# Patch embedding and last normalisation: units taken by twos over two PSUM banks, patches on four row groups

**Trace summary.** One profiled execution on the slowest core, in us unless ns is written; L12 is line 12 of the kernel. 1 busy time (PEld: TensorE's weight loads), 2 busy tenths in 40 slices (PEclk: granted clock), 3 DMA queues, 4 the chain that ended last, 5 costly groups with the idle time before them and its releaser, 6 DMA issues.

```text
span 3900.4 us, 95853 instructions
## 1 busy us (share of the span) xinstructions
PE 3699.5 (95%) x30726; PEld 2421.7 (62%) x30726; DVE 2585.5 (66%) x5501; ACT 2222.9 (57%) x4879; POOL 823.4 (21%) x1358
## 2 busy tenths in 40 slices
PE   8799999895999998989999999999999999999998
PEld 3366666533666664347777777777677777767765
DVE  2399999726999995256666666666566666666563
ACT  3366666563666665645555555555555555555554
POOL 0155555404555552210000000000000000000000
PEclk9799999997999999989999999999999999999999
DMA  1000000000000000000000000000000000000000
GB/s 55 1 1 0 0 0 0 0 1 1 0 0 0 0 0 1 1 1 3 3 4 3 3 3 4 3 3 3 5 3 3 3 3 4 3 3 3 4 3 4
DMA packets 28213, 13.21 MB, mean 3 GB/s; under 512 B 27728, under 2 KB 27792, under 8 KB 27920
## 3 DMA queue, kind: packets, MB, share of 16 engines
q1 hardware_dynamic: 28112, 11.92, 1.2%
HBM read 5.42 MB, written 6.49 MB: 3 GB/s over the span
## 4 chain that ended last, share of the span: by engine, by line
PE 55%; DVE 1%; issue 0%; ACT 0%; DVEq 0%; ACTq 0%
PE gl_ps L1338 15%; PE gl_ps L1328 10%; PE gl_ps L1313 8%; PE gl_ps L1329 7%; PE gl_ps L1394 2%; PE gl_ps L1389 1%; PE gl_ps L1387 1%; PE gl_ps L1388 1%; PE gl_ps L1362 1%; PE gl_ps L1402 1%; PE gl_ps L1372 1%; PE gl_ps L1367 1%; PE gl_ps L1360 1%; PE gl_ps L1319 1%; PE gl_ps L1378 1%; PE gl_ps L1397 1%
## 5 line engine op out<-in xcount | busy, mean ns | idle before, releaser
L1562 DVE TENSOR_REDUCE gl_mp<-gl_ps 128x1 f32<-128x396 f32 x1728 | 945.1, 566 | 702.0 <-PE gl_ps L1313 695.3
L1467 ACT ACTIVATE gl_p<-gl_ps 128x352 f32<-128x352 f32 (+1 forms) x1800 | 823.0, 462 | 573.9 <-PE gl_ps L1329 531.5
L1328 PE MATMUL gl_ps<-gl_qh,yhl 128*128 128x352 f32 (+1 forms) x1800 | 708.6, 394 | 4.7 <-issue 3.0
L1338 PE MATMUL gl_ps<-gl_p,yn 128*64 128x352 f32 x3456 | 606.6, 472 | 0.0
L1329 PE MATMUL gl_ps<-gl_ql,yhl 128*128 128x352 f32 (+1 forms) x1800 | 582.7, 324 | 0.0
L1313 PE MATMUL gl_ps<-yhl,gl_qpre 128*128 128x396 f32 x1728 | 566.1, 349 | 3.0 <-DVE gl_mp L1562 2.3
L954 POOL TENSOR_TENSOR att_t<-att_t,att_m 128x392 f32<-128x392 f32 x512 | 429.5, 844 | 258.9 <-DVE att_m L863 258.8
L1328 PEld LDWEIGHTS gl_ps<-gl_qh,yhl 128*128 128x128 f32 (+1 forms) x1800 | 340.1, 189 | 228.2 <-issue 197.1
L1689 POOL COPY gl_xc<-XA 128x352 f32 (+1 forms) x72 | 34.7, 483 | 1741.7 <-PE gl_ps L1362 1741.7
L763 ACT ACTIVATE att_e<-att_t 128x392 f32<-128x392 f32 x512 | 271.0, 530 | 191.9 <-POOL att_t L954 191.9
L867 DVE RECIPROCAL att_rden<-att_ps_o 128x196 f32<-128x196 f32 x256 | 351.5, 1373 | 10.5 <-PE att_ps_o L652 10.5
(11 more groups left out here) (263 smaller groups left out, 5515.4 us busy)
## 6 DMA issues: line engine op xcount, KB each, us to landing
out<-gl_res SPq DMA_DIRECT2D x72, 64.0 KB, 1.7
WE<-packed SPq DMA_DIRECT2D x1, 2731.5 KB, 9.1
out<-gl_res SPq DMA_DIRECT2D x72, 24.0 KB, 1.4
XA<-patches SPq DMA_DIRECT2D x1, 1176.0 KB, 18.2
WG<-packed SPq DMA_DIRECT2D x1, 930.5 KB, 11.9
XA<-patches SPq DMA_DIRECT2D x1, 392.0 KB, 13.2
txt_tok<-text SPq DMA_DIRECT2D x1, 64.0 KB, 3.2
```

The source lines that it names most:

```text
L1328: mm(o, y[:, 128 * k:128 * k + r], qh[:, :], start=True, stop=False)
L1338: mm(ps_o[64 * (k % 2):64 * (k % 2) + 64, 0:QC], v, p[k % RING][0:r, :], start=k < 2, stop=k >= KT - 3).then_inc(pe_pv, 1)
L1467: a_(p[k % RING][0:r, :], ps_s[k % 2][0:r, 0:QC], ACT.Exp).then_inc(act_p, 1)
L1562: v.tensor_reduce(mp[:, k:k + 1], ps_m[k % 2][:, 0:NC], AXX, ALU.max).then_inc(dve_mx, 1)
```

**Old kernel.**

| | value |
|---|---|
| time, median of 3 runs (lowest to highest) | 3905.26 us (3902.57 to 3906.31) |
| the profiled execution: time, span | 3902.26 us, 3900.4 us |
| busy share of the span: TensorE, VectorE, ScalarE, GpSimd | 95%, 66%, 57%, 21% |
| embedding phase, first matmul to last output | from 25.7 to 130.3 us |
| in 40 to 120 us: TensorE, VectorE, ScalarE busy | 80.0, 25.4, 39.7 us; granted clock 1.00 |
| norm phase, first matmul to last GpSimd result | from 1618.2 to 1685.8 us |
| in 1650 to 1690 us: TensorE, VectorE, ScalarE busy | 27.6, 12.6, 26.5 us; granted clock 0.93 |
| in 1690 to 1705 us, behind the norm phase | TensorE busy 11.3 us; granted clock 0.50 |
| ScalarE copy or exponential out of PSUM: 352, 396 columns | 462, 492 ns |

**Task.**

```python
h = jax.lax.conv_general_dilated(x, pe_w, (4, 4), 'VALID', dimension_numbers=('NCHW', 'OIHW', 'NCHW'))
h = h + pe_b[None, :, None, None]
t = h.reshape(B, C, H * W).transpose(0, 2, 1)
t = _layernorm(t, pe_ng, pe_nb)
...
h = jnp.concatenate([h, _L0_txt_ref(...)], axis=1)
h = h + _L0_attn_ref(_layernorm(h, axis=-1), ...)
```

**Modification.** The patches are stored on 128 partitions, with units 0 to 3 of every four on row groups 0 to 3, and the embedding weights are repeated on the four row groups. One step now takes two units (784 or 792 columns): two matmuls into two neighbouring PSUM banks, then one ScalarE or VectorE instruction over both banks. The rings are two deep, and the variance of the norm phase has one pair of banks. The loops of the embedding are unrolled, and the order of the stages in a step is new. Cut to its core:

```diff
-    ("pe_w", 128, 32), ("pe_b", 128, 1), ("pe_g", 128, 1), ("pe_nb", 128, 1),
+    ("pe_w", 128, 128), ("pe_b", 128, 1), ("pe_g", 128, 1), ("pe_nb", 128, 1),
...
-    patches = np.ascontiguousarray(windows_first(a)).reshape(32, UNITS * UTOK)
+    patches = windows_first(a).reshape(32, UNITS // 4, 4, UTOK).transpose(2, 0, 1, 3).reshape(128, UNITS // 4 * UTOK)
+    patches = np.ascontiguousarray(patches)
...
-            first, n_cols = STRIPS * UTOK, UNITS * UTOK
-            sp.dma_start(keep["XN"][0:32, 0:first], patches[:, 0:first]).then_inc(arrived[0], 16)
-            sp.dma_start(keep["XN"][0:32, first:n_cols], patches[:, first:n_cols]).then_inc(arrived[1], 16)
+            first, n_cols = UTOK, UNITS // 4 * UTOK
+            sp.dma_start(keep["XN"][:, 0:first], patches[:, 0:first]).then_inc(arrived[0], 16)
+            sp.dma_start(keep["XN"][:, first:n_cols], patches[:, first:n_cols]).then_inc(arrived[1], 16)
...
-    DEPTH, LAG = 4, 3
+    X, XN, peT, peb, eps = keep["X"], keep["XN"], keep["peT"], keep["peb"], keep["eps"]
+    TWOS = UNITS // 2
+    RING = 2
...
-        buf = lambda n: [ctx.enter_context(nc.sbuf_tensor(f"emb_{n}{i}", [128, UTOK], fp32)) for i in range(DEPTH)]
+        buf = lambda n: [ctx.enter_context(nc.sbuf_tensor(f"emb_{n}{i}", [128, 2 * UTOK], fp32)) for i in range(RING)]
         sq, ln, rs, t = buf("sq"), buf("ln"), buf("rs"), buf("t")
-        eps = keep["eps"]
-        bank = lambda n: [ctx.enter_context(nc.psum_tensor(f"emb_{n}{i}", [128, 512], fp32)) for i in range(DEPTH)]
-        xc, var = bank("xc"), bank("var")
+        banks = lambda n: [ctx.enter_context(nc.psum_tensor(f"emb_{n}{i}", [128, 1024], fp32)) for i in range(RING)]
+        xc, var = banks("xc"), banks("var")
+        both = lambda ap: ap.rearrange("p (h c) -> p h c", h=2)
+        seen = lambda ap: both(ap)[:, :, 0:UTOK]
         block = ctx.enter_context(nc.Block())
...
+            def embed(s):
+                if s >= RING:
+                    pe.wait_ge(dve_t, s - RING + 1)
+                for h in range(2):
+                    j, r = divmod(2 * s + h, 4)
+                    rows = slice(32 * r, 32 * r + 32)
+                    last = nc.tensor.matmul(xc[s % RING][:, 512 * h:512 * h + UTOK], peT[rows, :], XN[rows, j * UTOK:j * UTOK + UTOK], start=True, stop=True)
+                last.then_inc(pe_xc, 1)
+
+            def variance(s):
+                pe.wait_ge(act_sq, s + 1)
+                if s >= RING:
+                    pe.wait_ge(act_ln, s - RING + 1)
+                for h in range(2):
+                    last = nc.tensor.matmul(var[s % RING][:, 512 * h:512 * h + UTOK], w("mean2"), sq[s % RING][:, UTOK * h:UTOK * h + UTOK], start=True, stop=True)
+                last.then_inc(pe_var, 1)
...
-            steps(pe, [(0, embed), (1, variance)], lambda: pe.wait_ge(arrived[1], 16))
+            for s in range(TWOS + 1):
+                if s == RING:
+                    pe.wait_ge(arrived[1], 16)
+                if s < TWOS:
+                    embed(s)
+                if s >= 1:
+                    variance(s - 1)
...
+            def squares(s):
+                act.wait_ge(pe_xc, s + 1)
+                if s >= RING:
+                    act.wait_ge(pe_var, s - RING + 1)
+                nc.scalar.activation(both(sq[s % RING][:, :]), seen(xc[s % RING][:, :]), ACT.Square, bias=peb[:, :]).then_inc(act_sq, 1)
+
+            def logarithm(s):
+                act.wait_ge(pe_var, s + 1)
+                nc.scalar.activation(both(ln[s % RING][:, :]), seen(var[s % RING][:, :]), ACT.Ln, bias=eps[:, :]).then_inc(act_ln, 1)
+
+            def inverse(s):
+                act.wait_ge(act_ln, s + 1)
+                if s >= RING:
+                    act.wait_ge(dve_t, s - RING + 1)
+                nc.scalar.activation(rs[s % RING][:, :], ln[s % RING][:, :], ACT.Exp, scale=-0.5).then_inc(act_rs, 1)
...
-            steps(act, [(0, squares), (1, logarithm), (2, inverse)])
+            for s in range(TWOS + 1):
+                if s < TWOS:
+                    squares(s)
+                if s >= 1:
+                    logarithm(s - 1)
+                    inverse(s - 1)
...
+            def normalised(s):
+                dve.wait_ge(act_rs, s + 1)
+                if s >= RING:
+                    dve.wait_ge(dve_x, s - RING + 1)
+                nc.vector.scalar_tensor_tensor(both(t[s % RING][:, :]), seen(xc[s % RING][:, :]), peb[:, :], both(rs[s % RING][:, :]), ALU.add, ALU.mult).then_inc(dve_t, 1)
+
+            def gain(s):
+                dve.wait_ge(dve_t, s + 1)
+                nc.vector.tensor_scalar(X[:, unit_at(2 * s):unit_at(2 * s) + 2 * UTOK], t[s % RING][:, :], w("pe_g"), w("pe_nb"), ALU.mult, ALU.add).then_inc(dve_x, 1)
+
+            for s in range(TWOS + 1):
+                if s < TWOS:
+                    normalised(s)
+                if s >= 1:
+                    gain(s - 1)
...
-    PIECES, KT = PAIRS * NCH, -(-TOK // 128)
-    BANKS, QUAD = 4, 4
-    ROWS_FROM, ROWS_EVERY = NCH + 4, 2
+    TWOS, PER, KT = PAIRS * NCH // 2, NCH // 2, -(-TOK // 128)
+    RING, QUAD = 2, 4
+    ROWS_FROM = PER + 2
...
-        two = lambda n: [ctx.enter_context(nc.sbuf_tensor(f"nrm_{n}{i}", [128, NC], fp32)) for i in range(2)]
-        sq, ln, rs = two("sq"), two("ln"), two("rs")
-        bank = lambda n, k: [ctx.enter_context(nc.psum_tensor(f"nrm_{n}{i}", [128, 512], fp32)) for i in range(k)]
-        px, pv, pt = bank("px", BANKS), bank("pv", 2), bank("pt", 2)
+        buf = lambda n: [ctx.enter_context(nc.sbuf_tensor(f"nrm_{n}{i}", [128, 2 * NC], fp32)) for i in range(RING)]
+        sq, ln, rs = buf("sq"), buf("ln"), buf("rs")
+        px = [ctx.enter_context(nc.psum_tensor(f"nrm_px{i}", [128, 1024], fp32)) for i in range(RING)]
+        pv = ctx.enter_context(nc.psum_tensor("nrm_pv", [128, 1024], fp32))
+        pt = [ctx.enter_context(nc.psum_tensor(f"nrm_pt{i}", [128, 512], fp32)) for i in range(2)]
+        both = lambda ap: ap.rearrange("p (h c) -> p h c", h=2)
+        seen = lambda ap: both(ap)[:, :, 0:NC]
...
             def rotate(s):
-                if s >= BANKS:
-                    pe.wait_ge(dve_y, s - BANKS + 1)
-                nc.tensor.matmul(px[s % BANKS][:, 0:NC], w("rot2"), X[:, cols(s)], start=True, stop=True).then_inc(pe_rot, 1)
+                if s >= RING:
+                    pe.wait_ge(dve_y, s - RING + 1)
+                for h in range(2):
+                    last = nc.tensor.matmul(px[s % RING][:, 512 * h:512 * h + NC], w("rot2"), X[:, cols(s, h)], start=True, stop=True)
+                last.then_inc(pe_rot, 1)
 
             def variance(s):
                 pe.wait_ge(act_sq, s + 1)
-                if s >= 2:
-                    pe.wait_ge(act_ln, s - 1)
-                nc.tensor.matmul(pv[s % 2][:, 0:NC], w("mean2"), sq[s % 2][:, :], start=True, stop=True).then_inc(pe_var, 1)
+                if s >= 1:
+                    pe.wait_ge(act_ln, s)
+                for h in range(2):
+                    last = nc.tensor.matmul(pv[:, 512 * h:512 * h + NC], w("mean2"), sq[s % RING][:, NC * h:NC * h + NC], start=True, stop=True)
+                last.then_inc(pe_var, 1)
...
-            for s in range(PIECES + 1):
-                if s < PIECES:
+            for s in range(TWOS + 1):
+                if s < TWOS:
                     rotate(s)
+                if rows_group(s) is not None:
+                    rows_of_y(rows_group(s))
                 if s >= 1:
                     variance(s - 1)
-                if rows_group(s) is not None:
-                    rows_of_y(rows_group(s))
...
-                if s >= 2:
-                    act.wait_ge(pe_var, s - 1)
-                a_(sq[s % 2][:, :], px[s % BANKS][:, 0:NC], ACT.Square).then_inc(act_sq, 1)
+                if s >= RING:
+                    act.wait_ge(pe_var, s - RING + 1)
+                a_(both(sq[s % RING][:, :]), seen(px[s % RING][:, :]), ACT.Square).then_inc(act_sq, 1)
 
             def logarithm(s):
                 act.wait_ge(pe_var, s + 1)
-                a_(ln[s % 2][:, :], pv[s % 2][:, 0:NC], ACT.Ln, bias=keep["eps"][:, :]).then_inc(act_ln, 1)
+                a_(both(ln[s % RING][:, :]), seen(pv[:, :]), ACT.Ln, bias=keep["eps"][:, :]).then_inc(act_ln, 1)
 
             def inverse(s):
                 act.wait_ge(act_ln, s + 1)
-                if s >= 2:
-                    act.wait_ge(dve_y, s - 1)
-                a_(rs[s % 2][:, :], ln[s % 2][:, :], ACT.Exp, scale=-0.5).then_inc(act_rs, 1)
+                if s >= RING:
+                    act.wait_ge(dve_y, s - RING + 1)
+                a_(rs[s % RING][:, :], ln[s % RING][:, :], ACT.Exp, scale=-0.5).then_inc(act_rs, 1)
...
             def scaled(s):
                 dve.wait_ge(act_rs, s + 1)
-                nc.vector.tensor_tensor(Y[:, cols(s)], px[s % BANKS][:, 0:NC], rs[s % 2][:, :], ALU.mult).then_inc(dve_y, 1)
```

(76 more changed lines are left out.)

**Forecast.** The prediction took the two-deep rings to make every step one serial chain: 32 us more in the embedding, 28 in the norm phase and some 3 for turned tiles, summed as about 61 us, giving 3966 us, range 3936 to 4018.

**After the run.** The kernel now needs 1.4% more time.

The kernel became slower: 3962.49 us (median of 4 runs, 3957.63 to 3964.49) against 3905.78 us for the kernel before in the same comparison (4 runs). The ratio is 1.0145, with a 95% interval of 1.0133 to 1.0158.

A forecast was written before the change was run, and what follows sets the result against it.

The forecast's parts named there:

- this chain: Both phases: with two-deep rings every step is one serial chain from variance through logarithm, exponential and multiplication to the next TensorE instruction.
- The sum: Both changed phases together: losses in embedding and norm phase add to about 61 us, giving 3966 us.
- turned tiles: Norm phase: the turned tiles now lie on the serial chain too, costing some 3 us.
- The embedding term: Embedding phase: a step of two units takes about 8.4 us against 6.42, 32 us more over 16 steps.
- The chain from variance to the next embedding: Embedding, one step of two units: variance, logarithm, exponential and multiplication in series take 5.7 to 5.9 us.
- the embedding matmuls themselves: Embedding, one step of two units: the matmuls add 3.2 us without overlap on different row groups, 2.3 with.
- the step of 8.4 us: Embedding: serial chain plus embedding matmuls for two units, about 8.4 us against 6.42 before.
- the prediction's other case: Embedding phase: it speeds up instead, and the kernel takes about 3920 us; no separate chance given.
- The norm term: Norm phase: a step takes 5.75 us against 4.02, 28 us more over 16 steps, plus some 3 us for tiles.
- the prediction's chain: Norm phase: variances 1.65 us, logarithm to multiplication 2.7, rotations 1.4, in series; 28 us more over 16 steps.
- the fall of the clock: Norm phase: longer gaps bring TensorE to the slower rate, some 45 us more, about 4010 us; three chances in ten.
- The way to a faster kernel: Both phases: the two-deep ring holds nobody up, ScalarE sets the pace, TensorE at full rate, about 3860 us; faster 0.04.

**Why the prediction was right.**

**The main cause.** In both phases the next embedding or rotation needs a ring entry that the multiplication of two steps ago frees, and that multiplication waits for the exponential, the logarithm and the variance of its own step, and this variance stands directly ahead of it in TensorE's order. So a step is one chain, and TensorE stands still for 2.9 us in each. The embedding phase grew by 8.4 us through it and the norm phase by 52.9, of which 29.1 are the chain and 23.8 the clock that fell with these gaps (how this split was measured stands below). With the variance moved directly behind its own embedding or rotation on TensorE, logarithm and exponential directly behind their own square on ScalarE, and rings, widths and instructions as they are in the changed kernel, the time was 3889.6 us: 1.0145 times the kernel before became 0.9966, a difference of some 70 us (0.0179 times 3902 us). And a ring of two put alone into the kernel before, which takes its pieces one by one, made it 92 us slower (3902.3 to 3994.5), through chain and clock together. The prediction named this chain, and the kernel came out at 3962.5 us where it said 3966. The mechanism was right; that the number came so close was luck, as the next paragraphs show.

**The sum was right, its parts were not.** It had 32 us for the embedding, and 31 us for the norm phase with its turned tiles (63 us together, which it wrote down as about 61). Measured were 8.4 and 52.9 us. Two errors of opposite sign, 24 and 22 us, cancelled by luck.

**The embedding term was too large by 24 us.** The chain from variance to the next embedding was put at 5.7 to 5.9 us and measured 5.95. What was sized wrong most is the embedding matmuls themselves, put at 2.3 us with overlap and 3.2 without, and at about 2.5 in the step of 8.4 us. Two units on different row groups took 1.60 us at the slow rate: as long as one unit alone in the kernel before, so the passes of one ran beside those of the other. That is 0.85 us a step (8.4 against 7.55), 14 us over 16 steps. With all of them on one row group the same stretch took 2.91 us, and the phase 20.7 us more. This is what the Trainium skill says on its page TensorE: Matmul & The Clock Gate, section "Why this matters for your kernels": matmuls with a small contraction, placed on distinct row groups, run concurrently. This case's trace agrees, with 2.91 us against 1.60 for two units. A smaller part comes from the clock: some steps ran partly at the faster rate (6.84 us at the least against 7.55; the mean is 7.17), which is some 6 us over 16 steps. So the prediction's other case, that the embedding speeds up (3920 us), came true in part. The last 4 us are the two ends of the phase, which a count of 16 steps leaves out.

**The norm term was too small by 22 us.** With TensorE kept busy in its gaps by extra matmuls, the phase took 96.7 us, 29.1 more than before (steps with turned tiles took 6.29 us, as long as the changed kernel's own at the faster clock, so the extra matmuls cost nothing by themselves); the prediction's chain was 28 us, and 3 for the turned tiles. What it left out of the likeliest case is the clock. It named the fall of the clock with three chances in ten and put it at 45 us. It happened in part: the granted clock was 0.77, and cost 23.8 us (120.5 less 96.7). TensorE's gaps in this phase were 1.1 us at most before, most of them 0.4, and 2.9 us after. The Trainium skill, on the same page and in the same section, advises against long idle gaps between bursts of matmuls because they bring the clock down. The gaps here are slightly shorter than those it warns of, and the norm phase lost clock all the same: 0.77 in gaps of 2.9 us, 1.00 where they were filled to 0.9. The embedding does not follow it: without a gap it ran at half rate before, and with gaps of 2.9 us some of its matmuls ran at the faster one.

**The way to a faster kernel** that the prediction named was that the two-deep ring holds nobody up, with 3860 us. The ring did hold TensorE up in 14 of 16 steps of each phase. With the order changed it held TensorE up in none, and the kernel went to 3889.6 us; the embedding took 88.0 us there against 104.6 before, the norm phase 72.0 against 67.6. So taking units by twos with row groups pays in the embedding once the order fits. Of its 16.6 us some 12 are there at the slow rate (5.67 us for two units against 6.42), and the rest goes with the matmuls that ran at the faster one; what the width and what the row groups bring in this order was not separated. In the norm phase a step of two pieces took 4.22 us against 4.02 before, and it brings nothing.

**What to carry to other kernels.**

Double width paid for with half the ring is a trade: before making it, follow one ring entry from the instruction that frees it to the one that takes it, and look at what stands between them in the order of the same engine. If the instruction that starts the chain which frees the entry (here the variance) stands directly ahead of the one that takes it, the loop is serial, however little each engine is busy. A new order of the same instructions on two engines undid this here without a single bank more. And gaps of TensorE have two prices, waiting and clock: in the norm phase they were 29.1 and 23.8 us, and the estimate that left the second out was 22 us short.

**What was not expected of the hardware.**

- The embedding of the kernel before ran at half rate for its whole length, although TensorE had no gap: a float32 pair of 392 columns took 1.68 us there and one of 396 columns 0.93 us in the norm phase. The profile writes a granted clock of 1.00 from its start to 131 us, where it has its first change. So over this stretch only the durations tell the rate. In the changed kernel the first change is at 35 us, though four passes of the variance had taken 2.98 us at 28.12, as slow as at 0.50 later. With gaps in the same phase the changed kernel has a recorded 0.69, which is too high by that first stretch, and some embeddings ran at the fast rate (0.98 us for four passes instead of 1.68). Why the dense stream stayed slow was not tried.
- In the norm phase the clock swung between its levels with gaps of 2.9 us (0.77 in the mean). With the two-deep ring put alone into the kernel before, the gaps were 2.1 us between shorter bursts, and the clock was down for nearly all of the phase (0.54). With gaps of 0.9 us, the rest filled with extra matmuls, and of 0.9 to 1.3 us in the changed kernel with the new order, it stayed at 1.00. The length of the gaps alone does not tell the clock: in the embedding of that last kernel they were 1.1 to 1.8 us, and the granted clock was 0.69.
- Doubling the columns of an instruction cost ScalarE 0.33 us (0.587 to 0.914 for the square and the logarithm out of PSUM) and VectorE 0.41 us (0.626 to 1.034), but only 0.20 us for the gain in SBUF (0.475 to 0.680).
